# Attention: row copies on another engine, another destination for sum-only exponentials, and a newly planned order

## The edit

The copy of the three rows of maxima into q goes from VectorE to ScalarE, and the lists of both engines follow. The model that plans the lists gets longer latencies (400, 300, 250 and 250 ns) and a maximum of 609 ns. The sum-only exponentials write bf16 to four SBUF tiles in turn instead of f32 over their score bank, and wait for the one four places back.

```diff
--- before.py
+++ after.py
@@ -910,6 +910,7 @@
 RING = 12
 NS = 5
 NB = 2
+SPENT = 4
 LAG = 6
 QUAD = TPC
 VW = 32
@@ -1112,11 +1113,11 @@
 
 
     HEADS, ANCHOR = 6, {"pe": ("unit", 0), "act": ("low", LOWS[0]), "dve": ("max", 0), "pool": ("split", GROUPS[0])}
-    kinds = {"pe": ("row", "turn", "unit", "block", "value"), "act": ("low", "exp", "weight"),
-             "dve": ("negate", "rowcopy", "zcopy", "zraw", "max", "total"),
+    kinds = {"pe": ("row", "turn", "unit", "block", "value"), "act": ("rowcopy", "low", "exp", "weight"),
+             "dve": ("negate", "zcopy", "zraw", "max", "total"),
              "pool": ("split", "mask", "lift", "part", "zout", "vnext")}
-    latency = {"pe": 270, "act": 180, "dve": 150, "pool": 150}
-    length = {"unit": 222, "max": 598, "negate": 110, "split": 2500, "row": 260, "rowcopy": 600, "zcopy": 600,
+    latency = {"pe": 400, "act": 300, "dve": 250, "pool": 250}
+    length = {"unit": 222, "max": 609, "negate": 110, "split": 2500, "row": 260, "rowcopy": 600, "zcopy": 600,
               "turn": 450, "zraw": 200, "mask": 450, "lift": 900, "weight": 400, "part": 900, "total": 1100,
               "zout": 1500, "vnext": 1800}
     once, blocks, quads, units = [0], range(NBL), range(NQ), range(NU)
@@ -1243,6 +1244,7 @@
         zT = sb("zT", [P, CH])
         zraw = sb("zraw", [P, 2, NT, HD + 1])
         z = sb("z", [P, 2, NT, HD])
+        spent = sb("spent", [P, SPENT, KC], BF16)
         S = [ctx.enter_context(nc.psum_tensor(f"a_S{b}", [P, KC], F32)) for b in range(NS)]
         B = [ctx.enter_context(nc.psum_tensor(f"a_B{b}", [P, CH], F32)) for b in range(NB)]
         zacc = ctx.enter_context(nc.psum_tensor("a_zacc", [P, CH], F32))
@@ -1411,13 +1413,20 @@
                         if x == LOWS[0]:
                             wait_for(act, parted, h - 2, 1, 1)
                         act.wait_ge(unit_max, FREE + h * NU + x + 1)
+                        n = LOW_RANK[x] - SPENT + 1
+                        if n > 0 or later(h):
+                            act.wait_ge(low_summed, FREE + h * NLOW + n)
                         ps = S[S_BANK[x]][:, 0:w]
-                        nc.scalar.activation(ps, ps, ACT.Exp, bias=neg_c[:, b, i, c:c + 1],
+                        nc.scalar.activation(spent[:, LOW_RANK[x] % SPENT, 0:w], ps, ACT.Exp, bias=neg_c[:, b, i, c:c + 1],
                                              accum_out=sums_c[:, b, i, c:c + 1]).then_inc(low_summed, 1)
                     elif kind == "weight":
                         act.wait_ge(lifted, FREE + h + 1)
                         act.wait_ge(parted, FREE + h)
                         nc.scalar.activation(weight[:], lift[:], ACT.Exp).then_inc(weight_ready, 1)
+                    elif kind == "rowcopy":
+                        act.wait_ge(neg_T, FREE + h * NCH + TURN[x] + 1)
+                        nc.scalar.copy(q[QK_ROWS:, b, x * CH:(x + 1) * CH],
+                                       ring_bank("row", x)[QK_ROWS:ROWS, :]).then_inc(row_ready, 1)
                     elif kind == "exp":
                         w = block_width(x)
                         act.wait_ge(block_scored, h * NBL + x + 1)
@@ -1446,10 +1455,6 @@
                         dve.wait_ge(unit_max, FREE + h * NU + LAST_UNIT[x] + 1)
                         nc.vector.tensor_reduce(neg[:, b, rows], neg_c[:, b, rows, :], AX.X, ALU.min
                                                 ).then_inc(neg_ready, 1)
-                    elif kind == "rowcopy":
-                        dve.wait_ge(neg_T, FREE + h * NCH + TURN[x] + 1)
-                        nc.vector.tensor_copy(q[QK_ROWS:, b, x * CH:(x + 1) * CH],
-                                              ring_bank("row", x)[QK_ROWS:ROWS, :]).then_inc(row_ready, 1)
                     elif kind == "zcopy":
                         dve.wait_ge(valued, FREE + h * NQ + LAST_QUAD[x] + 1)
                         dve.wait_ge(z_T, FREE + h * NCH + TURN[x])
```

## The computation

```python
qk = jnp.einsum('bhqd,bhkd->bhqk', q, k)
qk = qk / jnp.float32(np.sqrt(s))
p = jax.nn.softmax(qk, axis=-1)
mask = jnp.triu(jnp.ones((s, s), dtype=p.dtype), k=0)
p = p * mask
z = jnp.einsum('bhqk,bhkd->bhqd', p, v)
```

## The kernel as it stood

| | us |
|---|---|
| median of 3 runs (5248.06 to 5258.39) | 5257.04 |
| the profiled execution's own time | 5251.23 |
| its span in the profile | 5249.5 |
| busy in the span: TensorE (PE) | 4533.9 (86%) |
| VectorE (DVE) | 4434.7 (84%) |
| ScalarE (ACT) | 3646.7 (69%) |
| GpSimd (POOL) | 1498.8 (29%) |
| row maxima, 4096 on VectorE, busy | 2493.8 |
| sum-only exponentials, 2304 on ScalarE, busy | 1518.0 |
| exponentials for probabilities, 2304 on ScalarE, busy | 1312.6 |
| score products, 4096 on TensorE, busy | 1290.2 |

### Profiler output for the unedited kernel

The page is one execution under the profiler, slowest core; times in us unless marked ns, Lnnn a source line. Parts: engine busy times, 40 slices in busy tenths (PEclk is TensorE's granted clock), DMA queues, the critical chain, the costliest instruction groups (busy, mean ns, idle before and its releaser), DMA issues. The chain is left out here.

```text
span 5249.5 us, 84897 instructions
## 1 busy us (share of the span) xinstructions
PE 4533.9 (86%) x21170; PEld 2147.2 (41%) x21170; DVE 4434.7 (84%) x7671; ACT 3646.7 (69%) x8666; POOL 1498.8 (29%) x2053
## 2 busy tenths in 40 slices
PE   6888888778788999899898898998989998499998
PEld 2333333345663233333233333333333332378887
DVE  5999999966556999999999999999999997476654
ACT  4555555522433899999999999999999998344443
POOL 3666666633001011111111111111111111344432
PEclk8999999999888899999999999999999999699999
DMA  3444434420004010011101100011101000212121
GB/s 121 132 131 130 130 130 131 133 76 27 1 23 98 1 15 13 4 15 15 14 3 16 15 13 8 11 15 14 15 4 15 13 3 3 85 62 65 58 64 53
DMA packets 201600, 246.20 MB, mean 47 GB/s; under 512 B 82980, under 2 KB 112551, under 8 KB 197687
## 3 DMA queue, kind: packets, MB, share of 16 engines
q1 hardware_dynamic: 198118, 234.55, 16.9%
q10 hardware_dynamic: 3024, 6.34, 0.4%
HBM read 219.07 MB, written 21.76 MB: 46 GB/s over the span
## 5 line engine op out<-in xcount | busy, mean ns | idle before, releaser
L1441 DVE TENSOR_REDUCE a_neg_c<-a_S 128x1 f32<-128x512 f32 x4096 | 2493.8, 683 | 49.8 <-PE a_S L1491 42.7
L1415 ACT ACTIVATE a_S<-a_S,a_neg_c 128x512 f32<-128x512 f32 (+3 forms) x2304 | 1518.0, 663 | 102.7 <-DVE a_neg_c L1441 99.0
L1491 PE MATMUL a_S<-a_k,a_q 96*128 96x512 bf16 x4096 | 1290.2, 394 | 226.0 <-ACT a_S L1415 158.5
L1425 ACT ACTIVATE a_prob<-a_B 128x512 f32<-128x512 f32 (+3 forms) x2304 | 1312.6, 598 | 145.1 <-PE a_B L1505 143.7
L1505 PE MATMUL a_B<-a_q,a_k 99*128 99x512 bf16 (+3 forms) x2304 | 799.1, 369 | 62.4 <-ACT a_prob L1425 41.9
L1491 PEld LDWEIGHTS a_S<-a_k,a_q 96*128 96x128 bf16 x4096 | 345.5, 99 | 1119.0 <-ACT a_S L1415 881.5
L1377 POOL TENSOR_TENSOR a_prob<-a_prob,a_keep 128x128 f32<-128x128 f32 x512 | 227.2, 454 | 1717.2 <-ACT a_prob L1425 1712.8
L400 DVE TENSOR_TENSOR_SCAN m_h<-m_dA,m_h_end,m_dBx 128x512 f32<-128x512 f32 x512 | 626.2, 1266 | 33.9 <-PE m_Y L499 20.9
L253 POOL TENSOR_TENSOR m_h<-m_h,m_crep 128x1024 f32<-128x1024 f32 x256 | 602.4, 2353 | 37.8 <-POOL m_h_end L249 1.9
L499 PE MATMUL m_Y<-m_h,ident 128*128 128x512 f32 x1024 | 502.4, 624 | 100.8 <-POOL m_h L253 100.7
L1415 ACT ACTIVATION_READ_ACCUMULATOR a_S<-a_S,a_neg_c 128x1 f32 x2304 | 559.5, 243 | 0.0
(11 more groups left out here) (323 smaller groups left out, 6107.0 us busy)
## 6 DMA issues: line engine op xcount, KB each, us to landing
m_brep<-bc_states SPq DMA_DIRECT2D x256, 256.0 KB, 3.2
m_crep<-bc_states SPq DMA_DIRECT2D x256, 256.0 KB, 3.2
x_cw<-expert_weights SPq DMA_DIRECT2D x128, 256.0 KB, 3.2
parts<-p_parts SPq DMA_DIRECT2D x48, 256.0 KB, 2.5
a_q<-parts SPq DMA_DIRECT2D x96, 128.0 KB, 6.3
a_k<-parts SPq DMA_DIRECT2D x96, 128.0 KB, 7.0
X<-in_L_attn_x SPq DMA_DIRECT2D x4, 1024.0 KB, 10.8
tail_x<-in_x_tiles SPq DMA_DIRECT2D x8, 512.0 KB, 3.9
```

The source lines that it names most:

```text
L1415: nc.scalar.activation(ps, ps, ACT.Exp, bias=neg_c[:, b, i, c:c + 1], accum_out=sums_c[:, b, i, c:c + 1]).then_inc(low_summed, 1)
L1425: nc.scalar.activation(prob[:, x % RING, 0:w], ring_bank("block", x)[:, 0:w], ACT.Exp).then_inc(prob_ready, 1)
L1441: nc.vector.tensor_reduce(neg_c[:, b, i, c:c + 1], S[S_BANK[x]][:], AX.X, ALU.max, negate=True).then_inc(unit_max, 1)
L1491: nc.tensor.matmul(S[S_BANK[x]][:], q[0:QK_ROWS, b, i * P:(i + 1) * P], k[0:QK_ROWS, b, c * KC:(c + 1) * KC], start=True, stop=True).then_ ...
```

## Forecast, written ahead of the run

The prediction took VectorE's row maxima in attention to bound the kernel. Moving the copies saves 92 us, with idle time unchanged and ScalarE still below VectorE: 5257 - 92 = 5165 us, range 5110 to 5215.

## Measured

The kernel now needs 0.81% less time.

The changed kernel takes 5211.85 us (median of 4 runs, 5210.55 to 5213.65) against 5255.93 us for the kernel before: ratio 0.9919, 95% interval 0.9902 to 0.9936, 44 us less. Its profiled span is 5208.8 us, 40.8 less than before.

The account below looks back on a forecast made before the run.

Parts of the forecast that it names:

- What bounds the kernel: Attention stage: VectorE's row maxima set the pace, VectorE busy about 2681 of 2755 us, ScalarE about 2546.
- The load that left VectorE: Attention: 128 row copies at 0.72 us each leave VectorE, taking 92 us off the path that sets the end.
- The destination was to relieve ScalarE by 157 us: Attention: 2304 sum-only exponentials writing SBUF save 68 ns each, about 157 us; ScalarE ends near 2470 us, below VectorE.
- The idle time was to stay as it was: Attention: VectorE's 74 us of idle time stays about as it is; with all of it gone, 5091 us.
- the case of no saving by the destination: Attention: ScalarE at 2627 us, above VectorE; stage ends at about 2700 with the same idle time, total near 5202 us.
- The new order was taken as neutral: Attention: the new order mainly assumes longer hand-over latencies and leaves VectorE's 74 us of idle time about unchanged.
- The strongest case against: Attention: row copies queue on ScalarE, TensorE stalls, VectorE idles 154 us more against 92 saved: 5319 us; chance of slower 0.09.

## Afterwards

### Why 92 us were expected and 44 came

The time, 5211.9 us, lies near the upper end of the 5110 to 5215 us that were forecast, and the gain is less than half of the 92 us. That the time is inside the range is owed to the range's width: the steps on the destination, on the idle time and on the new order failed.

**What bounds the kernel.** The prediction took the row maxima on VectorE as the pace of attention. That held for the kernel before: VectorE was busy 2685 of 2754 us, and cutting 1792 of ScalarE's exponentials for probabilities from 512 to 384 columns, about 188 us of its work (0.105 us each), gained only 29 us there. It did not hold for the changed kernel, where the same cut gained 89 us.

**The load that left VectorE.** The 128 row copies were put at 0.72 us each, 92 us. VectorE's busy time fell by 73 us. The copies themselves were 88 us of it; some 15 came back because VectorE now waits for a product 223 times instead of 31, and each maximum after a pause loses 0.08 us of overlap with the one ahead of it (192 x 0.08). The size of this term was right, and a part of it was lost again by the pauses.

**The destination was to relieve ScalarE by 157 us.** This step failed. The forecast took 68 ns between two mean durations, 699 ns for the sum-only exponential into PSUM and 631 for the one that writes SBUF, as the price of the destination. With the sum-only exponentials put back on their score bank and all else as changed, the kernel took 5214.3 us, 2 more than the changed kernel's 5211.9. From start to start the sum-only exponential holds ScalarE 0.57 us with either destination, the other one 0.47. The two differ in more than where they write: the sum-only one takes its bias from a tile, a value for each partition, and sums up, and no run separates these. The Trainium skill, "ScalarE: Activation LUTs", section "What ACT_TABLE_LOAD costs", says that each such pointer operand adds about 93 ns; the 0.10 us between 0.57 and 0.47 agrees. The same page of the Trainium skill, section "Step-by-step: what each stage is for", says that PSUM is the faster destination for ScalarE; that agrees as well, the median duration being 680 ns into PSUM and 712 into SBUF, but the starts and the time don't show it. So ScalarE ended at 2609 us of work and not at 2470, level with VectorE's 2612. The score bank was not free sooner either: VectorE waited for a product 213 times with the old destination and 223 times with the new one.

**The idle time was to stay as it was.** This step failed too, and it is where the missing gain went. The forecast named the case of no saving by the destination and put it at 5202 us, still with the old idle time; idle time is not a constant that is added to the larger load. VectorE's idle time rose from 69 to 107 us, and its waits for score products alone by 40 us. The chain in the trace is: ScalarE gives back a score bank (one of five that TensorE writes its products to) late, the next product waits, the maximum waits. That ScalarE's work is what holds it was shown by the same cut in both kernels, about 188 us by the distance between starts: it gained 29 us in the kernel before, and 89 us in the changed one (5211.9 to 5123.0), where VectorE's waits for a product went from 223 to 35. Between the two kernels with the cut the whole change gains 104 us (5227.1 to 5123.0), more than the 92 that were forecast, and VectorE is idle 52 and 51 us. This is the main cause of the small gain: **the change made ScalarE a second limit beside VectorE**, by its load and by the order together. The rates suggest how the load does it. A head has 256 maxima and 144 pairs of exponentials, so 1.78 maxima to a pair; at 0.60 us a maximum, that is 1.07 us of VectorE to 1.14 us of ScalarE for a full-width pair. While VectorE does nothing but maxima, ScalarE falls behind. VectorE's other tasks let it catch up, the row copies among them, and those went over to ScalarE.

**The new order was taken as neutral.** It is not. The new planning numbers alone, with copies and destination as before, made the kernel 40 us slower (5297.4). The copies alone, put into ScalarE's list in the old order, made it 23 us slower (5280.4). Together they are 44 us faster. With copies and destination as changed but the old latencies in the planner it is 5201.9 us. So of the orders tried only those planned with the copies on ScalarE pay, and about 10 us of what was missing went to the longer latencies. That the longer latencies alone lost the missing gain is ruled out, as 37 of the 92 us are still missing with the old ones. VectorE is idle 106 us in that kernel too, but only 41 of them are waits for score products; 55 are waits ahead of the two copies behind the value products, and what causes these stays open.

**How much of it is load, and how much its place.** Load alone does not explain it. Cutting each row copy on ScalarE from 0.58 to 0.18 us took 50 us off that engine and gained 8; 36 us of them turned into waits for maxima and for blocks at the same places. Narrower exponentials, spread over the whole head, gave 89 us for 188. And the same narrowing was worth 64 us with only the copies moved and 81 us with only the order changed, though ScalarE had 144 us less to do than VectorE in the latter. So both halves of the change raise ScalarE's hold on the pace, and the runs do not split the missing 48 us between them. Nor is ScalarE all of it when the copies are moved alone: VectorE is still idle 137 us there with the narrower exponentials. How much another order would give was not tried.

**The strongest case against.** The forecast's way to a slower kernel, TensorE stalling on copies that queue on ScalarE, shows up in the kernel with the copies moved alone: 5280.4 us, with 67 us of TensorE's waits for copies against 24 before. How much of VectorE's 118 us of new idle time they caused was not measured. In the changed kernel, with its own order, these waits were 30 us.

**What the clock added.** Behind the last maximum the kernel after is 6 us shorter, with TensorE's granted clock at 1.00 and not 0.79. Nothing shows that the change brought this. The other 34 us of the gain lie in the stretch of the maxima.

### What to carry to other kernels

Before work is moved from the busiest engine to the next one, add up both loads as they will be: where they come close and hand over to each other through a few buffers, expect idle time to grow by a good part of the gain (here 38 of 92 us), and try the receiver's side by cutting its work in both kernels. Loads apart are no proof that it is free: with the new order alone ScalarE had 144 us less to do and still held VectorE up. Price an instruction by the distance between starts in a run without pauses, and compare like with like (operands, accumulator, destination) before a difference is put down to one of them. An order of work planned from a model belongs to its loads: here each half of this change made the kernel slower, and both together faster, so a half that loses alone says little on the whole.

### What the runs showed of the hardware

- An exponential's destination, f32 in PSUM or bf16 in SBUF, changed nothing in the 0.57 us for which it holds ScalarE; it added some 30 ns to its end (medians 680 and 712 ns), which the kernel's time did not show.
- A copy of 3 x 512 elements from PSUM takes 696 ns on VectorE and 578 ns on ScalarE; one of 3 x 32 takes 178 ns on ScalarE.
- ScalarE's durations grow in a run without pauses (0.66 us after a pause, 0.81 us in the run shown, kernel before) while the starts stay 1.14 us a pair apart. So a longer mean duration there went with an engine that is never idle, and not with a slower instruction.
- Row maxima of 128 x 512 elements last 0.68 us on VectorE and start 0.60 us apart in a run without pauses, so each pause costs 0.08 us beside its length.
- The same 177 products at attention's end kept TensorE busy 32.8 us at a mean granted clock of 0.79, and 26.1 us at 1.00.
